# Eight transformer stages in one launch: in the SwiGLU mixtures the gate and up products run two experts ahead of the down product, and the second expert's weights are split on ScalarE and GpSimd

## The chip, the cores and the metric

The kernel runs on all 8 cores of one Trainium2 chip. Each core has five engines with queues of their own: TensorE (PE in the rows, its weight loads PEld), VectorE (DVE), ScalarE (ACT), GpSimd (POOL) and SyncE (SP, which issues the DMAs here). They work in the order in which instructions stand in their queues, and wait for each other by semaphores. The metric is the device time in microseconds (us) of the slowest core, from one launch to its end. The cores don't exchange data: two cores share one of four batch entries, both compute all of it up to the last layer, and each writes one half.

## What is computed

A chain of four layers on x of shape (4, 512, 128), float32. Only the last layer is touched by the change. It is a mixture of SwiGLU experts, an attention, and the same mixture again:

```python
def _swiglu(x, wg, wu, wd):
    return jax.nn.silu(x @ wg) * (x @ wu) @ wd
xf = x.reshape(-1, H)                                   # H = 128, hidden 256
xn = (xf - mu) * jax.lax.rsqrt(var + LN_EPS) * ln_scale + ln_bias
probs = jax.nn.softmax(xn @ gate_w.T, axis=-1)          # 8 experts
tk_probs, tk_idx = jax.lax.top_k(probs, 2)
tk_probs = tk_probs / (jnp.sum(tk_probs, axis=-1, keepdims=True) + EPS)
w = jnp.sum(tk_probs[..., None] * onehot, axis=1)       # onehot of tk_idx
out = _swiglu(xf, sWg, sWu, sWd)                        # the shared expert
for e in range(8):
    out = out + w[:, e:e + 1] * _swiglu(xf, Wg[e], Wu[e], Wd[e])
# in the layer, the input of the mixture is layernorm(x):
x = x + 0.5 * L3_ffn(layernorm(x))
x = x + L3_attn(layernorm(x))
x = x + 0.5 * L3_ffn(layernorm(x))
```

## The kernel before

Nothing is scheduled by a tool: the order on each engine is that in which its method of a class (`pe`, `dve`, `act`, `pool`, `sync`) writes the instructions, one class per stage. `SwigluMoe` is one mixture. Call 0 works on 512 tokens (4 tiles of 128), call 1 on the core's own 256. All eight experts and the shared one (number 0) are computed for all tokens, so 9 experts, and each result is added to x with its weight.

For each expert e there are these steps. `up(e)` on TensorE (L736) makes gate and up products into banks 0 to 3 of PSUM: four outputs of 3 matmuls each, since `product` (L71, its matmuls are L75, L76 and L79) multiplies in two parts: weights and tokens are split into a high part (rounded to fp32r) and the rest, and high x high, rest x high and high x rest are added. `silus(e)` on ScalarE (L786) applies SiLU to banks 0 and 1, and `hidden(e)` on VectorE (L693) multiplies that with banks 2 and 3 into `h`. `down(e)` on TensorE (L759) multiplies `h` with the down weights into bank 4 or 5, and VectorE adds the result, times the token's weight, to x (L727).

The weights of an expert (384 KB in call 0) are loaded by SyncE into a ring of 4 slots (`SLOTS`). Load e for e from 4 on waits until `down(e - 4)` is done, because the slot also holds the down weights. In call 0 `split_weights` makes the two parts of an expert's gate and up weights on VectorE (L674 rounds, L676 subtracts); they are kept for call 1, which therefore splits nothing and loads the down weights alone (128 KB).

Between `up(0)` and `up(1)` stands the gate. `norm2` normalizes again, GpSimd takes the root (L218), TensorE transposes (L241), ScalarE scales (L254), TensorE makes the logits in bank 4 (L771), VectorE copies them (L702) and works out softmax, rank and weights (to L716); ScalarE's exponential in it is L793. `down(0)` waits for this through `added`, since bank 4 holds the logits and the weights are needed for the addition.

The waits that set the order around the change: `up(e)` waits until both halves of `h` of expert e - 1 are written, as they free banks 0 to 3. `hidden(e)` waits until `down(e - 2)` has read the pair of slots in `h` that it overwrites (two pairs in turn). `Norm.dve` has an argument `waiting`: what VectorE does while GpSimd takes the root.

Of the kernel before, what the change touches and what calls it, by code (L numbers as in the profile page):

```python
# [8 lines left out]
F32 = mybir.dt.float32  # L9
# [55 lines left out]
def after(eng, sem, value):  # L65

    if value > 0:
        eng.wait_ge(sem, value)
# [551 lines left out]
class SwigluMoe:  # L620
# [5 lines left out]
    def __init__(self, m, call, tiles):  # L626
        self.m, self.call, self.tiles, self.n = m, call, tiles, tiles * P
        self.s = m.sems(f"l3f{call}", "const logits exp_in exp up_ready g_ready silu h_ready y_ready added x_split "
                                      "w_high w_split load0 load1 load2 load3")
        self.loads = [self.s.load0, self.s.load1, self.s.load2, self.s.load3]  # L630
        *self.ring, self.sg, self.h, self.gw, self.tri, self.w, self.g, self.q, self.xa = m.carve(
            *[(3 * HID,)] * self.SLOTS, (2, S), (4, S), (NE,), (NE, NE), (TB, NE + 1), (TB * NE * NE,),
            (TB * NE * NE,), (S,))
        self.wh, self.wl, xh, xl = m.carve((NE + 1, 2 * HID), (NE + 1, 2 * HID), (S,), (S,), of=m.parts)
        self.xh, self.xl = xh[:, 0:self.n], xl[:, 0:self.n]
        self.norm = Norm(m, m.x, m.xn, tiles)
        self.turn = Turn(m, self.norm, [(m.xt[:, :], None, None), (xh, None, None)])
        self.norm2 = Norm(m, m.x, m.xn2, tiles, twice=True)
        self.turn2 = Turn(m, self.norm2, [(self.xa, "l3_s", "l3_b")])
# [21 lines left out]
        eng.wait_ge(self.loads[e % self.SLOTS], 16 * (e // self.SLOTS + 1))  # L661

    def pool(self, eng):
        self.norm.pool(eng)
        self.norm2.pool(eng)

    def split_weights(self, eng, e):

        s = self.s
        if self.call:  # L670
            return
        w = self.ring[e % self.SLOTS][:, 0:2 * HID]
        self.loaded(eng, e)
        eng.tensor_copy(self.wh[:, e, :], w).then_inc(s.w_high, 1)  # L674
        eng.wait_ge(s.w_high, e + 1)
        eng.tensor_tensor(self.wl[:, e, :], w, self.wh[:, e, :].bitcast(F32), ALU.subtract).then_inc(s.w_split, 1)  # L676

    def dve(self, eng, ch):
# [2 lines left out]
        self.split_weights(eng, 0)  # L681
        self.turn.wait(eng)
        eng.tensor_tensor(self.xl, m.xt[:, 0:self.n], self.xh.bitcast(F32), ALU.subtract).then_inc(s.x_split, 1)  # L683
        self.norm2.dve(eng, ch)
        self.split_weights(eng, 1)

        def hidden(e):
            eng.wait_ge(s.up_ready, e + 1)

            after(eng, s.y_ready, e - 1)  # L690
            for j in range(2):
                eng.wait_ge(s.silu, 2 * e + j + 1)
                eng.tensor_tensor(self.h[:, e % 2 * 2 + j, 0:self.n], self.sg[:, j, 0:self.n],  # L693
                                  m.bank[2 + j][:, 0:self.n], ALU.mult).then_inc(s.h_ready, 1)

        hidden(0)

        eng.wait_ge(s.const, 32)
        eng.wait_ge(s.logits, 1)
# [16 lines left out]
        ch.link(eng.memset(self.w[:, 0:nt, 0:1], 0.5))  # L716
        eng.sem_inc(s.added, 1)
        for e in range(NE + 1):
            if e + 2 <= NE:
                self.split_weights(eng, e + 2)  # L720
            if e < NE:
                hidden(e + 1)

            eng.wait_ge(s.y_ready, e + 1)
            eng.wait_ge(s.added, e + 1)
            for t in range(nt):
                last = eng.scalar_tensor_tensor(out=m.x[:, t, :], in0=m.bank[4 + e % 2][:, t * P:t * P + P],  # L727
                                                scalar=self.w[:, t, e:e + 1], in1=m.x[:, t, :], op0=ALU.mult,
                                                op1=ALU.add)
            last.then_inc(s.added, 1)  # L730
        eng.wait_ge(s.added, NE + 2)

    def pe(self, eng):
        m, s, nt = self.m, self.s, self.tiles

        def up(e):  # L736
            if self.call == 0:
                eng.wait_ge(s.w_split, e + 1)

            after(eng, s.h_ready, 2 * e)  # L740
            for half, bank in ((0, 0), (1, 2)):
# [9 lines left out]
        def down(e):  # L751
            self.loaded(eng, e)
            eng.wait_ge(s.h_ready, 2 * e + 2)

            eng.wait_ge(s.added, max(e, 1))
            w = self.ring[e % self.SLOTS][:, 2 * HID:3 * HID].rearrange("p (a n) -> p a n", a=2)
            for t in range(nt):
                for a in range(2):
                    last = eng.matmul(m.bank[4 + e % 2][:, t * P:t * P + P],  # L759
                                      self.h[:, e % 2 * 2 + a, t * P:t * P + P], w[:, a, :], start=(a == 0),  # L760
                                      stop=(a == 1))
# [1924 lines left out]
```

## Time and profile before

| | us |
|---|---|
| median of 3 runs | 967.74 (966.13 to 983.73) |
| the profiled execution's own time | 968.7 |
| span of its slowest core (5) | 966.8 |
| spans of the others | 949.8 to 963.2 |

Of the page for core 5:

| engine | busy us | share of the span |
|---|---|---|
| TensorE, matmuls | 798.5 | 83% |
| VectorE | 554.0 | 57% |
| ScalarE | 440.4 | 46% |
| GpSimd | 328.6 | 34% |

Call 0 of the mixture runs from about 794.6 to 850.7 us of the span, the attention to about 927, call 1 to the end. The shares above are means over all four layers. TensorE's clock has two levels, 2.4 GHz (granted clock 1.00) and 1.2 GHz (0.50). In a row of the timeline the first number is the start in us from the span's start, the second the length; a number in brackets is how long the engine had been idle before, and what ended that.

### The profile page before, as it was taken

To read this page: it belongs to the slowest core of one execution; us is meant where nothing else is said; L and a number is where in the kernel's file an instruction comes from. 1 tells how busy PE (TensorE), PEld (TensorE's weight loads), DVE (VectorE), ACT (ScalarE), POOL (GpSimd) and SP (SyncE) were. 2 spreads that over 40 slices of the span, in tenths; PEclk is the share of its full clock that TensorE was granted. 3 is DMA by queue.
4 is the path that set the end of the run, shared out by engine and by line. 5 is a ranking of instruction groups with operands and counts; after the bars stand their busy time and mean duration, and the time that the engine had idled before them with its cause. 6 is when DMAs were issued, how large, how long until landed. Compare 5 with 4: busy or idle time off the path is not lost. (4 is left out here: it accounts for less than half of the span.)

```text
span 966.8 us, 14320 instructions; the slowest of 8 cores (949.8 to 966.8 us)
## 1 busy us (share of the span) xinstructions
PE 798.5 (83%) x4727; PEld 563.2 (58%) x4727; DVE 554.0 (57%) x1494; ACT 440.4 (46%) x991; POOL 328.6 (34%) x395
## 2 busy tenths in 40 slices
PE   4766667658879898888879889998789988987978
PEld 2324444435658633555568657756567756854767
DVE  4544544434444376455444468858578857756854
ACT  2444544433067303455377376626286603216742
POOL 1023333333033163333523297504198500002510
PEclk9656767766879999899989999998999998988999
DMA  8395777760121240000130312010132102200001
GB/s 262 118 263 176 219 204 212 193 183 2 29 104 45 66 142 0 1 2 1 46 112 22 125 55 83 25 40 2 47 126 76 40 5 82 64 3 1 2 24 34
DMA packets 57259, 78.23 MB, mean 81 GB/s; under 512 B 5585, under 2 KB 41441, under 8 KB 56930
## 3 DMA queue, kind: packets, MB, share of 16 engines
q1 hardware_dynamic: 57186, 77.31, 26.6%
q8 instruction: 39, 0.64, 0.3%
q14 instruction: 34, 0.28, 0.1%
HBM read 57.25 MB, written 20.05 MB: 80 GB/s over the span
## 5 line engine op out<-in xcount | busy, mean ns | idle before, releaser
L1244 ACT ACTIVATE arena<-arena,small 128x512 f32<-128x512 f32 (+3 forms) x160 | 104.6, 654 | 199.6 <-DVE small L1232 199.0
L75 PE MATMUL bank<-parts 128*128 128x512 f32 (+1 forms) x346 | 143.0, 413 | 25.7 <-ACT arena L601 9.5
L1209 POOL TENSOR_SCALAR arena<-arena,small 128x512 f32<-128x512 f32 (+3 forms) x160 | 99.7, 628 | 152.8 <-DVE small L1254 152.6
L158 PE MATMUL bank<-idle 128*128 128x512 f32 x284 | 110.2, 494 | 41.4 <-ACT arena L1286 34.5
L1274 PE MATMUL bank<-mats,arena 128*128 128x128 f32 x544 | 105.8, 322 | 36.3 <-POOL arena L1209 24.0
L79 PE MATMUL bank<-parts 128*128 128x512 f32 (+1 forms) x346 | 135.1, 390 | 0.0
L76 PE MATMUL bank<-parts 128*128 128x512 f32 (+1 forms) x346 | 135.1, 390 | 0.0
L1232 DVE CUSTOM_DVE_ANT_0 arena<-bank,arena 128x512 f32<-128x512 f32 (+3 forms) x128 | 74.4, 583 | 80.6 <-PE bank L1219 80.6
L1274 PEld LDWEIGHTS bank<-mats,arena 128*128 128x128 f32 x544 | 76.8, 163 | 63.0 <-POOL arena L1209 29.0
L158 PEld LDWEIGHTS bank<-idle 128*128 128x128 f32 x284 | 61.5, 220 | 71.1 <-ACT arena L1286 42.9
L75 PEld LDWEIGHTS bank<-parts 128*128 128x128 f32 x346 | 67.3, 195 | 52.4 <-issue 24.1
L218 POOL TENSOR_TENSOR rstd<-var,mhalf 128x4 f32<-128x4 f32 (+1 forms) x15 | 14.6, 973 | 181.5 <-DVE var L202 181.5
L79 PEld LDWEIGHTS bank<-parts 128*128 128x128 f32 x346 | 67.4, 195 | 14.3 <-DVE parts L683 0.7
L1288 DVE COPY arena<-bank 128x512 f32<-128x512 f32 (+2 forms) x80 | 46.1, 578 | 50.8 <-PE bank L1274 50.6
L76 PEld LDWEIGHTS bank<-parts 128*128 128x128 f32 x346 | 67.6, 195 | 10.9 <-issue 1.0
L887 POOL TENSOR_TENSOR parts<-arena,parts 128x256 fp32r<-128x256 f32 x68 | 53.3, 787 | 31.8 <-ACT parts L879 31.8
L460 POOL TENSOR_TENSOR parts<-arena,parts 128x256 fp32r<-128x256 f32 (+1 forms) x32 | 35.0, 1108 | 77.0 <-ACT parts L453 77.0
L1306 PE MATMUL bank<-arena 128*32 128x128 f32 (+1 forms) x1088 | 61.1, 330 | 0.0
L1128 ACT ACTIVATE arena<-bank 128x512 f32<-128x512 f32 x68 | 40.8, 600 | 39.3 <-PE bank L79 39.2
L1306 PEld LDWEIGHTS bank<-arena 128*32 128x32 f32 (+1 forms) x1088 | 44.2, 140 | 22.7 <-issue 20.8
L1555 POOL TENSOR_TENSOR arena<-arena 128x512 f32<-128x512 f32 x16 | 20.3, 1271 | 103.4 <-DMA arena<-shift 103.4
L601 ACT ACTIVATE arena<-bank,arena 128x512 f32<-128x512 f32 x64 | 42.4, 678 | 25.7 <-PE bank L79 25.6
(327 smaller groups left out, 1468.4 us busy)
## 6 DMA issues: line engine op xcount, KB each, us to landing
shift<-arena SPq DMA_DIRECT2D x16, 1024.0 KB, 5.5
arena<-in_l_w SPq DMA_DIRECT2D x68, 192.0 KB, 3.5
arena<-in_l_w SPq DMA_DIRECT2D x16, 514.0 KB, 5.0
arena<-shift SPq DMA_DIRECT2D x24, 256.0 KB, 8.1
arena<-shift SPq DMA_DIRECT2D x8, 768.0 KB, 8.4
arena<-shift SPq DMA_DIRECT2D x8, 512.0 KB, 8.5
arena<-shift SPq DMA_DIRECT2D x4, 1024.0 KB, 9.1
arena<-in_l_w SPq DMA_DIRECT2D x9, 384.0 KB, 3.1
```

The source lines that it names most:

```text
L75: pe.matmul(out, wh, xh, start=start, stop=False)
L76: pe.matmul(out, wl, xh, start=False, stop=False)
L79: return pe.matmul(out, wh, xl, start=False, stop=stop)
L158: pe.matmul(bank[:, :], self.idle[:, 0:P], self.idle[:, :], start=True, stop=True)
L601: eng.activation(h[:, slot, :], m.bank[2 * which + j][:, :], ACT.Gelu, bias=self.ring[e % self.SLOTS][:, c:c + 1]).then_inc(done, 1)
L887: eng.tensor_tensor(self.wl[:, k, :], self.both(p), self.wh[:, k, :].bitcast(F32), ALU.subtract).then_inc(self.s.w_split, 1)
L1209: eng.tensor_scalar(sc, sc, self.at(self.rc, i), 1.0, ALU.mult, ALU.mult).then_inc(s.scaled, 1)
L1232: eng.tensor_tensor_reduce(self.slot(self.sc, i), self.banks[i % len(self.banks)][:, 0:self.width(i)], self.extra(n, q), self.factor(n), 3 ...
L1244: eng.activation(sc, sc, ACT.Exp, scale=-1.0, bias=self.at(self.stats, i), accum_out=self.at(self.sums, i)).then_inc(s.exp, 1)
L1274: last = eng.transpose(bank[:, k * P:k * P + P], sc[:, k * P:k * P + P], self.m.mat("ident"))
L1288: eng.tensor_copy(dst, src).then_inc(s.copied_dve, 1)
L1306: ins = eng.matmul(self.bank_of(j)[self.rows(n), q * P:q * P + P], self.v(n, k), pt[:, k * P:k * P + P], start=first and k == 0, stop=last ...
```

## The change

It has two parts.

The products `up` are made two experts ahead of `down` instead of one: `up(0)` and `up(1)` stand ahead of the gate's transposes, and in the loop `up(e + 2)` stands ahead of `down(e)`. `h` gets a third pair of slots, and `hidden(e)` waits for `down(e - 3)`. VectorE's and ScalarE's orders follow: the product of expert 0 stands within the second norm, that of expert 1 and its activations ahead of the logits' copy and the exponential, and in the loop the split and the product of one expert later stand ahead of the addition.

The weights of expert 1 are split by ScalarE (the rounding, ahead of its first activations) and GpSimd (the subtraction, between its two roots) in call 0. The ring keeps its 4 slots.

```diff
@@ __init__
         *self.ring, self.sg, self.h, self.gw, self.tri, self.w, self.g, self.q, self.xa = m.carve(
-            *[(3 * HID,)] * self.SLOTS, (2, S), (4, S), (NE,), (NE, NE), (TB, NE + 1), (TB * NE * NE,),
+            *[(3 * HID,)] * self.SLOTS, (2, S), (6, S), (NE,), (NE, NE), (TB, NE + 1), (TB * NE * NE,),
@@ pool
         self.norm.pool(eng)
+        if self.call == 0:
+            eng.wait_ge(s.second_high, 1)
+            eng.tensor_tensor(self.wl[:, 1, :], self.both(1), self.wh[:, 1, :].bitcast(F32),
+                              ALU.subtract).then_inc(s.second_split, 1)
         self.norm2.pool(eng)
@@ dve
-        self.norm2.dve(eng, ch)
-        self.split_weights(eng, 1)
 
         def hidden(e):
             eng.wait_ge(s.up_ready, e + 1)
 
-            after(eng, s.y_ready, e - 1)
+            after(eng, s.y_ready, e - 2)
...
-        hidden(0)
+        self.norm2.dve(eng, ch, lambda: hidden(0))
+        self.split_weights(eng, 2)
+        hidden(1)
...
         for e in range(NE + 1):
+            if e + 3 <= NE:
+                self.split_weights(eng, e + 3)
             if e + 2 <= NE:
-                self.split_weights(eng, e + 2)
-            if e < NE:
-                hidden(e + 1)
+                hidden(e + 2)
@@ pe
         up(0)
+        up(1)
         self.turn2.pe(eng)
...
         for e in range(NE + 1):
-            if e < NE:
-                up(e + 1)
+            if e + 2 <= NE:
+                up(e + 2)
             down(e)
@@ act
         self.turn.act(eng)
+        if self.call == 0:
+            self.loaded(eng, 1)
+            eng.activation(self.wh[:, 1, :], self.both(1), ACT.Copy).then_inc(s.second_high, 1)
         silus(0)
         self.turn2.act(eng)
+        silus(1)
...
-        for e in range(1, NE + 1):
+        for e in range(2, NE + 1):
             silus(e)
```

The order on TensorE in call 0 of the kernel before, from the last output of `up(0)` (bank3) over the gate's transposes (xn2) and logits (128x8) to the first output of `up(1)`:

```order
L79 MATMUL bank3<-parts 128x512
L241 MATMUL bank6<-mats,xn2 128x128 x2
L241 MATMUL bank7<-mats,xn2 128x128 x2
L771 MATMUL bank4<-arena 128x8 x4
L75 MATMUL bank0<-parts 128x512
```

The same place after the change, from the last two outputs of `up(1)`, which now stand ahead of the transposes (L783 is the logits' line there):

```order
L79 MATMUL bank2<-parts 128x512
L75 MATMUL bank3<-parts 128x512
L76 MATMUL bank3<-parts 128x512
L79 MATMUL bank3<-parts 128x512
L241 MATMUL bank6<-mats,xn2 128x128 x2
L241 MATMUL bank7<-mats,xn2 128x128 x2
L783 MATMUL bank4<-arena 128x8 x4
L75 MATMUL bank0<-parts 128x512
```

The 12 matmuls of `up(1)` have moved from behind the logits to ahead of the transposes; the bank0 row behind the logits now belongs to `up(2)`.

VectorE in call 0 of the kernel before, from the variance of the second norm to the logits' copy: normalization (xn2), split of expert 1 (CAST and TENSOR_TENSOR into parts), product of expert 0 (bank2, bank3):

```order
L202 TENSOR_SCALAR var<-mv 128x4
L209 TENSOR_SCALAR xn2<-x,mv,rstd 128x128 x4
L674 CAST parts<-arena 128x512
L676 TENSOR_TENSOR parts<-arena,parts 128x512
L693 TENSOR_TENSOR arena<-arena,bank2 128x512
L693 TENSOR_TENSOR arena<-arena,bank3 128x512
L702 COPY gate0<-bank4 128x32
```

The same place after the change (the split is L682 and L684, the product L699, the copy L710):

```order
L202 TENSOR_SCALAR var<-mv 128x4
L699 TENSOR_TENSOR arena<-arena,bank2 128x512
L699 TENSOR_TENSOR arena<-arena,bank3 128x512
L209 TENSOR_SCALAR xn2<-x,mv,rstd 128x128 x4
L682 CAST parts<-arena 128x512
L684 TENSOR_TENSOR parts<-arena,parts 128x512
L699 TENSOR_TENSOR arena<-arena,bank2 128x512
L699 TENSOR_TENSOR arena<-arena,bank3 128x512
L710 COPY gate0<-bank4 128x32
```

The product of expert 0 now stands ahead of the normalization, the split is that of expert 2, and the product of expert 1 stands ahead of the logits' copy.

VectorE after the change behind the gate, from the weights of the gate (MEMSET) on: the first turns of the loop. The rows read as in the kernel before, where L716, L674, L676, L693 and L727 stand in the same pattern:

```order
L724 MEMSET arena 128x4
L682 CAST parts<-arena 128x512
L684 TENSOR_TENSOR parts<-arena,parts 128x512
L699 TENSOR_TENSOR arena<-arena,bank2 128x512
L699 TENSOR_TENSOR arena<-arena,bank3 128x512
L735 SCALAR_TENSOR_TENSOR x<-bank4,arena,x 128x128 x4
L682 CAST parts<-arena 128x512
L684 TENSOR_TENSOR parts<-arena,parts 128x512
```

What moved is which expert a row belongs to: the first split here is that of expert 3 (before: 2), the product that of expert 2 (before: 1), the addition that of expert 0 as before, and the split behind it that of expert 4 (before: 3), the first whose slot is loaded a second time.

## Rows read from the trace of the kernel before

**Rows 1.** Windows, core 5: stretch, length, busy time per engine, granted clock, DMA share, GB/s

```profile
807.60:811.00 3.40, 3.40 (x10) 2.72 (x10) 2.52 (x10) 2.35 (x4) 0.00 (x0) 0.50 0.01 2
...
815.50:845.00 29.50, 29.25 (x177) 25.98 (x178) 21.75 (x53) 8.17 (x14) 0.00 (x0) 1.00 0.23 68
```

**Rows 2.** Timeline, core 5, one expert of call 0: start, us, engine, line, operation, count [idle before]

```profile
820.27 0.48 PE L75 MATMUL bank<-parts 128*128 128x512 f32 x1
...
822.87 0.40 PE L79 MATMUL bank<-parts 128*128 128x512 f32 x1
...
823.11 1.95 PE L759 MATMUL bank<-arena 128*128 128x128 f32 x16
823.30 1.28 DVE L693 TENSOR_TENSOR arena<-arena,bank 128x512 f32<-128x512 f32 x2 [0.57 <-PE bank L79]
...
824.81 0.48 PE L75 MATMUL bank<-parts 128*128 128x512 f32 x1
...
826.14 0.41 DVE L674 CAST parts<-arena 128x512 fp32r<-128x512 f32 x1
...
826.59 0.69 DVE L676 TENSOR_TENSOR parts<-arena,parts 128x512 fp32r<-128x512 f32 x1
```

**Rows 3.** Timeline, core 5, the gate stretch of call 0

```profile
800.57 0.50 PE L75 MATMUL bank<-parts 128*128 128x512 f32 x1 [1.14 <-ACT parts L252]
...
803.47 0.39 PE L79 MATMUL bank<-parts 128*128 128x512 f32 x1
...
807.95 0.19 DVE L702 COPY gate<-bank 128x32 f32<-128x32 f32 x1 [0.69 <-PE bank L771]
...
813.32 1.91 PE L759 MATMUL bank<-arena 128*128 128x128 f32 x15 [0.16 <-DVEq L717]
...
815.75 0.47 PE L75 MATMUL bank<-parts 128*128 128x512 f32 x1 [0.41 <-DVE arena L693]
```

**Rows 4.** Timeline, core 1, the same gate stretch of call 0

```profile
790.18 0.95 PE L241 MATMUL bank<-mats,xn 128*128 128x128 f32 x4 [0.58 <-DVE xn L209]
...
793.01 0.19 DVE L702 COPY gate<-bank 128x32 f32<-128x32 f32 x1
...
798.38 3.59 PE L759 MATMUL bank<-arena 128*128 128x128 f32 x16 [2.21 <-DVEq L717]
```

**Rows 5.** Timeline, core 5, call 1 (half the tokens)

```profile
934.23 0.28 PE L79 MATMUL bank<-parts 128*128 128x256 f32 x1
...
935.35 0.44 PE L241 MATMUL bank<-mats,xn 128*128 128x128 f32 x2 [0.84 <-DVE xn L209]
...
937.22 0.17 DVE L702 COPY gate<-bank 128x16 f32<-128x16 f32 x1 [1.15 <-PE bank L771]
...
941.74 1.13 PE L759 MATMUL bank<-arena 128*128 128x128 f32 x8 [3.10 <-DVEq L717]
...
951.52 0.38 PE L75 MATMUL bank<-parts 128*128 128x256 f32 x1
...
954.06 0.38 PE L75 MATMUL bank<-parts 128*128 128x256 f32 x1
```

**Rows 6.** Loads behind another and their landing; ACT and POOL groups by form; timeline, core 5

```profile
797.47 1.37 SPq L658 DMA_DIRECT2D arena<-in_l_w  x3
...
arena<-in_l_w SPq DMA_DIRECT2D x1, 384.0 KB, 4.3
...
L453 ACT ACTIVATE parts<-arena 128x512 fp32r<-128x512 f32 x16 | 9.8, 615 | 0.0
...
L460 POOL TENSOR_TENSOR parts<-arena,parts 128x512 fp32r<-128x512 f32 x16 | 21.0, 1310 | 14.0 <-ACT parts L453 14.0
...
801.83 1.29 ACT L786 ACTIVATE arena<-bank 128x512 f32<-128x512 f32 x2 [1.31 <-PE bank L79]
...
802.72 1.01 POOL L218 TENSOR_TENSOR rstd<-var,mhalf 128x4 f32<-128x4 f32 x1 [5.50 <-DVE var L202]
```

**Rows 7.** Weight loads of call 0 issued singly: count, size, median us to landing

```profile
arena<-in_l_w SPq DMA_DIRECT2D x5, 384.0 KB, 3.1
```

More of the change, by code:

```diff
@@ L628, in __init__ @@
         self.s = m.sems(f"l3f{call}", "const logits exp_in exp up_ready g_ready silu h_ready y_ready added x_split "
-                                      "w_high w_split load0 load1 load2 load3")
+                                      "w_high w_split second_high second_split load0 load1 load2 load3")
         self.loads = [self.s.load0, self.s.load1, self.s.load2, self.s.load3]
         *self.ring, self.sg, self.h, self.gw, self.tri, self.w, self.g, self.q, self.xa = m.carve(
-            *[(3 * HID,)] * self.SLOTS, (2, S), (4, S), (NE,), (NE, NE), (TB, NE + 1), (TB * NE * NE,),
+            *[(3 * HID,)] * self.SLOTS, (2, S), (6, S), (NE,), (NE, NE), (TB, NE + 1), (TB * NE * NE,),
             (TB * NE * NE,), (S,))
@@ L663, in pool, with both @@
     def pool(self, eng):
+        s = self.s
         self.norm.pool(eng)
+        if self.call == 0:
+            eng.wait_ge(s.second_high, 1)
+            eng.tensor_tensor(self.wl[:, 1, :], self.both(1), self.wh[:, 1, :].bitcast(F32),
+                              ALU.subtract).then_inc(s.second_split, 1)
         self.norm2.pool(eng)
+    def both(self, e):
+        return self.ring[e % self.SLOTS][:, 0:2 * HID]
     def split_weights(self, eng, e):
@@ L671, in split_weights @@
             return
-        w = self.ring[e % self.SLOTS][:, 0:2 * HID]
+        w, nth = self.both(e), e if e > 1 else e + 1
         self.loaded(eng, e)
         eng.tensor_copy(self.wh[:, e, :], w).then_inc(s.w_high, 1)
-        eng.wait_ge(s.w_high, e + 1)
+        eng.wait_ge(s.w_high, nth)
         eng.tensor_tensor(self.wl[:, e, :], w, self.wh[:, e, :].bitcast(F32), ALU.subtract).then_inc(s.w_split, 1)
@@ L683, in dve @@
         eng.tensor_tensor(self.xl, m.xt[:, 0:self.n], self.xh.bitcast(F32), ALU.subtract).then_inc(s.x_split, 1)
-        self.norm2.dve(eng, ch)
-        self.split_weights(eng, 1)
         def hidden(e):
             eng.wait_ge(s.up_ready, e + 1)
-            after(eng, s.y_ready, e - 1)
+            after(eng, s.y_ready, e - 2)
             for j in range(2):
                 eng.wait_ge(s.silu, 2 * e + j + 1)
-                eng.tensor_tensor(self.h[:, e % 2 * 2 + j, 0:self.n], self.sg[:, j, 0:self.n],
+                eng.tensor_tensor(self.h[:, e % 3 * 2 + j, 0:self.n], self.sg[:, j, 0:self.n],
                                   m.bank[2 + j][:, 0:self.n], ALU.mult).then_inc(s.h_ready, 1)
-        hidden(0)
+        self.norm2.dve(eng, ch, lambda: hidden(0))
+        self.split_weights(eng, 2)
+        hidden(1)
         eng.wait_ge(s.const, 32)
@@ L737, in up @@
             if self.call == 0:
-                eng.wait_ge(s.w_split, e + 1)
+                if e == 1:
+                    eng.wait_ge(s.second_split, 1)
+                else:
+                    eng.wait_ge(s.w_split, e if e else 1)
             after(eng, s.h_ready, 2 * e)
@@ L759, in down @@
                     last = eng.matmul(m.bank[4 + e % 2][:, t * P:t * P + P],
-                                      self.h[:, e % 2 * 2 + a, t * P:t * P + P], w[:, a, :], start=(a == 0),
+                                      self.h[:, e % 3 * 2 + a, t * P:t * P + P], w[:, a, :], start=(a == 0),
                                       stop=(a == 1))
```

## The prediction

> **What bounds the kernel now.** The change touches only the two `SwigluMoe` calls of the last layer, so I read the trace there: first the windows of each stretch, then the timeline of one expert in the steady part, then the timeline from the first product to the first down product, on the slowest core (5) and on core 1. The profiled execution took 968.7 us; the median of the runs is 967.74, 1.0 lower, so a change is worked out against 968.7 and its difference is then laid on the median.
>
> From expert 2 on, TensorE is the bound of call 0: it is busy 29.25 of 29.50 us at a granted clock of 1.00, the 2.4 GHz level [rows 1]. One expert there takes 824.81 - 820.27 = 4.54 us: `up` 823.11 - 820.27 = 2.84 and `down` 824.81 - 823.11 = 1.70 [rows 2]. VectorE follows: the hidden product (L693) begins 0.43 after the last matmul of `up` begins and takes 1.28, so it ends at 824.58, and the next `up`, which waits for it, starts at 824.81 when `down` has been issued. So the product has 0.2 us of slack and no more. The split of a later expert's weights takes 1.14 (826.14 to 826.59 + 0.69) and lies in the time left on VectorE [rows 2].
>
> Ahead of the first down product it is not TensorE's work that binds but the gate: tokens, logits, softmax and rank on VectorE. From the logits' copy to `down(0)` are 813.32 - 807.95 = 5.37 us [rows 3], and 798.38 - 793.01 = 5.37 on core 1 [rows 4]. On core 5 `up(1)` ran at half clock (0.50, the 1.2 GHz level) [rows 1] and filled that time, so TensorE waited only 0.16 us; on core 1 it waited 2.21 [rows 4]. In call 1, with half the tokens, it waits 3.10 us [rows 5]. These waits are what a second `up` can fill.
>
> **The change part by part.** Core 5's clock times are used throughout, at full clock first.
>
> 1. *The second split on ACT and POOL.* ACT's copy is bounded by its groups of the same form: 0.615 us, and POOL's subtraction 1.31 [rows 6]. It has to wait for load 1: issued at 797.47, 4.3 to land, so 801.8. The copy is done at 802.4. The two SiLU activations behind it on ACT began at 801.83 and take 1.29 [rows 6]; they now end at 803.7. VectorE's product cannot begin before 803.47 + 0.43 = 803.9 [rows 2, 3], and needs the second activation only at 804.5: hidden, with 0.8 to spare. POOL is free at 803.8 instead of 802.7, its reciprocal root (1.01) [rows 6] ends at 804.8, and VectorE comes to it only at 805.2: hidden, with 0.4 to spare. Cost 0. With that cover gone (a load 1 us later) it would be 0.2 to 0.6. VectorE is freed of 1.14 us, which was not on the end.
>
> 2. *`up(1)` ahead of the gate's tokens.* The product of expert 0 now runs from 803.9 to 805.18, and `up(1)`, which needs its banks, from about 805.3 to 808.16. Only then do the transposes of the gate's tokens come. On core 1, at full clock, from transposes to logits' copy took 793.01 - 790.18 = 2.83 [rows 4]: 810.99 here. But ACT makes the gate's tokens first and expert 1's two activations after them (about 809.7 to 811.0), and the product of expert 1 now stands ahead of the logits' copy on VectorE; its second half starts at 811.05 and takes 0.64. The copy comes at 811.7, and `down(0)` 5.37 later at 817.1, where it was 813.32 [rows 3]: **+3.75**. Queued behind it are every down product and every addition to x.
>
> 3. *What that buys.* `up(2)` is done in the wait, from 811.9 to 814.7. Behind `down(0)` the code is as before: a split and a product on VectorE, then the next `up`, 815.75 - 813.32 = 2.43 after `down(0)` [rows 3]. After it one `up` fewer is left, 2.84. Call 0 up to here: 3.75 - 2.84 = **+0.9**. Bounds: at best nothing but the wait of core 1 is filled, -2.2; at worst the whole 3.75 is paid.
>
> 4. *The steady part.* Being one further ahead changes nothing in TensorE's 4.54 us, which it had full. The product frees its banks no earlier, as it follows its own `up`. The third pair of slots in `h` has nothing to save: `down` did not wait for it.
>
> 5. *The split one expert further ahead, with the same four slots.* This is the term I take to be the largest. Load e + 4 may start only when `down(e)` is done, and took 3.1 us to land [rows 7]. Before, its split stood two experts later on VectorE, nine us on, and the load was hidden. Now `split_weights(e + 4)` is the very next thing after the addition of expert e, and the product of expert e + 3 is queued behind it, for which `up(e + 4)` waits. From the start of `down(e)` to the start of `up(e + 4)` are 1.95 (`down`) + 3.1 + 1.14 + 1.28 [rows 2, 7] and about 0.2 for the hand-overs = 7.7. After `up(e + 4)` comes `down(e + 2)`, 2.84 later: two experts in 10.5 us at least, against 9.08 now. `up(4)`, `up(6)` and `up(8)` are held. Started at `down(0)`: up(4) 7.7, up(6) 18.2, up(8) 28.7, and without the loads up(8) would be at 2.43 + 5 x 4.54 = 25.1. **+3.6**. Bounds: 0 if VectorE finds each load landed; with a landing of 4.3, as of the load behind another [rows 6], three times 1.2 more: +7.2. I take 3.1, since here too each is issued singly.
>
> 6. *Call 1.* No splits, and its loads (only the down weights) are needed by `down` alone: part 5 does not apply. The product of expert 0 starts 0.3 after 934.23 and takes about half of 1.28; `up(1)` begins at 935.4 and takes 1.5 (2.53 for an expert [rows 5], less about 1.0 for `down`). The transposes move from 935.35 to 936.9, and with ACT's and VectorE's detour of 0.4 the whole chain by 1.95, none of it hidden, since TensorE waits 3.10 for the gate there [rows 5]. `down(0)` goes from 941.74 to 943.7. One `up` fewer behind it, 1.55: **+0.4**. Bounds -1.5 and +1.95.
>
> 7. *The clock.* TensorE now waits 1.4 us ahead of `up(1)`, 1.0 and 0.9 around the gate's matmuls, and 2.4 ahead of `down(0)`. On core 1 a wait of 2.21 was followed by a `down(0)` of 3.59 us at half clock in place of 1.95 [rows 2, 4]. Of these 1.64 the wait for VectorE behind `down(0)` hides 0.7. I take **+1.0**; bounds 0 (it stays up) and +3.3 (`up(1)` at half clock as well, which is 2.4 longer: its 12 matmuls took 2.84 at full clock).
>
> Sum: 0.9 + 3.6 + 0.4 + 1.0 = +5.9 on 968.7, and on the median 967.74 + 5.9 = **973.7 us**. That is 0.6%.
>
> A rule of the Trainium skill speaks against the change (TensorE: Matmul & The Clock Gate, section "A second HAM failure mode: psum-queue depth-cycling"): short, frequent waits between groups of matmuls that cycle through banks can make the clock go down and up again over and over. By it the sum would be that of the third rival below. The trace of before does not show it: through waits of 0.2 us per expert the granted clock stayed 1.00 [rows 1].
>
> **The rivals.**
>
> *The loads don't hold (0.13).* VectorE finds the loads landed when it comes to the split, because TensorE behind `down(0)` is slowed by something else first. For it: 3.1 is a median, and the split before the loop's first load has landed long ago. Against it: a load would have to land within 1.7 us, 3.1 less the 1.4 that two experts lose [rows 7]. Time: 973.7 - 3.6 = 970.1.
>
> *Faster (0.07).* `up(2)` fills the gate's wait (2.21 on core 1, 3.10 in call 1) [rows 4, 5] and the gate itself is not later, because the slowest core's path to `down(0)` is set by something else than the transposes' place. Then call 0 gains 2.2 and call 1 1.55, and nothing is lost on the way: 967.74 - 3.8 = 964.0; with the loads held all the same, 967.6. It decides at one point: `down(0)` no later after the first `up` than the 12.75 us (813.32 - 800.57) [rows 3] of before. TensorE works in order, and the transposes stand behind `up(1)`, which speaks against it.
>
> *The clock falls in the rhythm (0.12).* TensorE waits about 1.4 us once per two experts in part 5. If after each of three such waits one `up` runs at half clock, its 12 matmuls cost 2.4 more each time (2.84 at full clock, about 5.2 at half): +7.2, so 980.9; if all five experts do, it is 987 and more. For it: core 1's slow `down(0)` after a wait [rows 4]. Against it: 1.4 of 10.5 us is little, and a wait of 0.84 us in call 1 [rows 5] left the clock up.
>
> *The forecast (0.68).* Both held terms as above.
>
> **How the numbers follow.** Forecast 0.68, loads hidden 0.13, clock 0.12, faster 0.07. The forecast's own range is 971 to 977, by the clock's 0 to 3.3. The range for 8 in 10 takes in the case of hidden loads and leaves out most of the clock rival and the faster one: 969.5 to 979.0. What a measurement of this kernel can tell from no change is taken as 2%, 19 us: no case but the upper end of the clock rival reaches it. Faster by over 2%: 0.01; within 2%: 0.96; slower by over 2%: 0.03.
>
> **What the profile after would show.** Right: in call 0, from the first matmul of `up(0)` to the first of `down(0)` 16.5 us instead of 12.75; waits of VectorE's L682 for the weight loads, about 1.5 us each; `up(4)`, `up(6)`, `up(8)` late by 0.7 to 1.5 and the pair of experts at 10.5 us instead of 9.08; in call 1 `down(0)` 11.2 us after `up(0)`'s first matmul instead of 9.2, with TensorE waiting about 3 us all the same. Wrong: no wait of VectorE for a load; `down(0)` at its old distance; ACT waiting for load 1 with the first product late by more than 0.3. A granted clock of 0.50 within the steady part would give the time to the clock rival.

## The result, and the profile after

The changed kernel took 979.67 us (median; 973.5 to 994.51), the kernel before 971.08 over eleven runs, the three of the table above among them: ratio 1.0099, 95% interval 1.0071 to 1.0128. Against the 2% that a measurement of this kernel can tell it is no change, and a small loss in sign. The forecast was 973.7 with 979.0 as the upper end, so the time lies 0.7 above the range. The profiled execution took 973.5, where the one of before took 968.7.

Timeline of the changed kernel, core 7 (its slowest), the gate stretch of call 0, which answers to [rows 3, 4]:

```profile
802.46 0.47 PE L75 MATMUL bank<-parts 128*128 128x512 f32 x1 [1.17 <-ACT parts L252]
...
804.34 0.17 DVE L202 TENSOR_SCALAR var<-mv 128x4 f32<-128x4 f32 x1
804.52 1.29 POOL L668 TENSOR_TENSOR parts<-arena,parts 128x512 fp32r<-128x512 f32 x1 [5.43 <-ACT parts L803]
805.76 1.01 POOL L218 TENSOR_TENSOR rstd<-var,mhalf 128x4 f32<-128x4 f32 x1
805.79 1.28 DVE L699 TENSOR_TENSOR arena<-arena,bank 128x512 f32<-128x512 f32 x2 [1.28 <-PE bank L79]
806.99 1.11 DVE L209 TENSOR_SCALAR xn<-x,mv,rstd 128x128 f32<-128x128 f32 x4
807.22 0.47 PE L75 MATMUL bank<-parts 128*128 128x512 f32 x1 [1.47 <-DVE arena L699]
...
810.06 0.60 PE L241 MATMUL bank<-mats,xn 128*128 128x128 f32 x4
...
813.29 0.18 DVE L710 COPY gate<-bank 128x32 f32<-128x32 f32 x1
...
818.65 3.62 PE L770 MATMUL bank<-arena 128*128 128x128 f32 x16 [2.16 <-DVEq L725]
...
825.07 0.43 DVE L682 CAST parts<-arena 128x512 fp32r<-128x512 f32 x1 [1.64 <-DMA arena<-in_l_w]
```

The product of expert 0 (L699, 805.79) comes first, then `up(1)` (807.22), and only then the gate's transposes (L241, 810.06). From the logits' copy to `down(0)` are 818.65 - 813.29 = 5.36 us, as before (5.37): the chain is as long as it was and starts later. The last row is the new wait for a weight load. VectorE's waits by line on this core from 800 to 862 us (total us, times, longest):

```profile
DVE parts L682 <- DMA arena<-in_l_w: 9.3, 6, 2.1
```

One of the six (0.92) is for load 0, as before; the other five, 1.35 to 2.09 each, stand in the loop and are new.

Windows of core 7, for [rows 1] (the steady part) and for `down(0)`:

```profile
818.65:822.00 3.35, 3.35 (x16) 3.35 (x17) 2.26 (x4) 0.00 (x0) 0.00 (x0) 0.50 0.00 0
825.00:851.10 26.10, 23.68 (x141) 20.47 (x140) 16.93 (x40) 6.00 (x10) 0.00 (x0) 1.00 0.21 62
```

TensorE was busy 29.25 of 29.50 us; now it is 23.68 of 26.10, at the 2.4 GHz level (1.00) all the same. `down(0)` ran at 1.2 GHz (0.50). Call 1 on this core, for [rows 5]:

```profile
942.66 0.38 PE L241 MATMUL bank<-mats,xn 128*128 128x128 f32 x2
...
944.72 0.17 DVE L710 COPY gate<-bank 128x16 f32<-128x16 f32 x1
...
949.40 1.13 PE L770 MATMUL bank<-arena 128*128 128x128 f32 x8 [2.85 <-DVEq L725]
950.28 0.36 PE L75 MATMUL bank<-parts 128*128 128x256 f32 x1
...
952.81 0.38 PE L75 MATMUL bank<-parts 128*128 128x256 f32 x1
```

I divide the span at VectorE's statistics of the norms (L197), which open call 0, the attention and call 1; call 1 is taken to the start of the last addition to x, and some 4 us follow it. The figures of before are means over the eight cores of the first profile, those of the changed kernel over the 24 cores of three profiles (the first, e4 and e10). The profiles of e0, e2, e3, e7 and e8 come from slow executions, in which the cores of one die took over 1% longer than those of the other, so none of them enters these means.

| us | before | changed | difference |
|---|---|---|---|
| start of call 0 | 785.2 | 790.8 | +5.6 |
| call 0 | 56.01 | 61.48 | +5.47 |
| within it, start to `down(0)` | 18.08 | 22.69 | +4.61 |
| attention | 76.59 | 76.47 | -0.1 |
| call 1 | 35.52 | 35.04 | -0.48 |
| span, mean of the cores | 957.3 | 967.8 | +10.5 |

So the two calls cost **+5.0 us** (4.5 if only the first profile of each kernel is taken). The start of call 0 is no cost of the change: the code ahead of it is the same in all 17 profiles here, and its mean over the cores lies anywhere from 784.3 to 799.1; in the first two profiles it is 785.2 and 785.8. The medians say 8.6, and the ratio's interval 7 to 12. What the runs say of that gap stands in the next section.

### The profile page after: what moved, and what is told of

It is laid out like the page before. It is cut to its first block and busy times, and to the rows that moved or that the text cites. A ratio compares the mean times of both kernels' runs of the same rounds, so it can differ in the third digit from the quotient of the medians.

```text
span 971.4 us, 14320 instructions; the slowest of 8 cores (955.3 to 971.4 us)
## 1 busy us (share of the span) xinstructions
PE 802.0 (83%) x4727; PEld 564.7 (58%) x4727; DVE 555.5 (57%) x1492; ACT 440.5 (45%) x992; POOL 328.7 (34%) x396
## 5 line engine op out<-in xcount | busy, mean ns | idle before, releaser
L158 PE MATMUL bank<-idle 128*128 128x512 f32 x284 | 109.1, 490 | 43.6 <-ACT arena L1302 36.8
L1290 PEld LDWEIGHTS bank<-mats,arena 128*128 128x128 f32 x544 | 76.6, 162 | 56.6 <-POOL arena L1225 22.4
L218 POOL TENSOR_TENSOR rstd<-var,mhalf 128x4 f32<-128x4 f32 (+1 forms) x15 | 14.6, 973 | 181.1 <-DVE var L202 181.1
L1322 PE MATMUL bank<-arena 128*32 128x128 f32 (+1 forms) x1088 | 60.3, 328 | 0.0
L1571 POOL TENSOR_TENSOR arena<-arena 128x512 f32<-128x512 f32 x16 | 20.3, 1270 | 94.4 <-DMA arena<-shift 94.3
```

Source lines behind the costliest of these rows:

```text
L158: pe.matmul(bank[:, :], self.idle[:, 0:P], self.idle[:, :], start=True, stop=True)
L1290: last = eng.transpose(bank[:, k * P:k * P + P], sc[:, k * P:k * P + P], self.m.mat("ident"))
L1322: ins = eng.matmul(self.bank_of(j)[self.rows(n), q * P:q * P + P], self.v(n, k), pt[:, k * P:k * P + P], start=first and k == 0, stop=last ...
```

## The experiments

Means over the eight cores of each profile, in us; "ratio" is to the kernel before on the same chip.

| run | `down(0)` after the start | call 0 | call 1 | ratio (95%) |
|---|---|---|---|---|
| before, first profile | 18.08 | 56.01 | 35.52 | |
| changed, first profile | 22.37 | 61.15 | 34.88 | 1.0099 (1.0071 to 1.0128) |
| e0 before, unchanged | 18.40 | 57.54 | 35.54 | 0.9928 (0.9874 to 0.9982) |
| e8 before, unchanged | 18.32 | 56.39 | 35.54 | 1.0070 (0.9996 to 1.0143) |
| e4 changed | 22.65 | 61.44 | 35.04 | 1.0099 (1.0055 to 1.0143) |
| e10 changed | 23.06 | 61.84 | 35.20 | 1.0102 (1.0000 to 1.0205) |
| e1 five slots | 22.77 | 58.70 | 34.91 | 1.0064 (1.0014 to 1.0113) |
| e2 split only | 20.15 | 59.70 | 35.58 | 1.0025 (0.9973 to 1.0077) |
| e3 waits filled | 23.22 | 61.16 | 34.38 | 1.0086 (1.0014 to 1.0158) |
| e5 five slots, split on VectorE | 22.43 | 57.60 | 35.21 | 0.9994 (0.9949 to 1.0040) |
| e7 opening only | 22.18 | 60.76 | 38.12 | 1.0041 (0.9999 to 1.0084) |
| e6 gate first | 22.33 | 56.30 | 34.15 | 0.9892 (0.9823 to 0.9961) |
| e9 gate first again | 22.00 | 56.48 | 34.52 | 1.0105 (1.0010 to 1.0201) |
| e11 before, five slots | 18.41 | 58.17 | 35.92 | 1.0064 (1.0002 to 1.0126) |
| e12 as e5, filled ahead of `up(0)` | 22.16 | 58.44 | 35.25 | none |
| e13 as e6, filled ahead of `up(0)` | 21.81 | 56.83 | 34.20 | none |
| e14 before, filled ahead of `up(0)` | 18.05 | 56.01 | 35.57 | 1.0059 (0.9972 to 1.0147) |

**e1: one more weight slot, so that no load waits for a down product.**

```diff
-    SLOTS = 4
+    SLOTS = 5
```

> The changed kernel with a ring of 5 slots in place of 4, so that load e + 5 waits for down(e) and is needed no earlier than load e + 4 was in the kernel before. Load theory: VectorE's waits for weight loads in call 0 (9.3 us in all, 6 of them) fall to those of the first two loads, the down products come every 4.54 us again from down(1) on, and call 0 is 3.6 us shorter than in the changed kernel (61.2 to 57.6 from the first norm to the attention's). Ratio to the kernel before about 1.001 by the profiles, 1.006 if the remaining 4 us of the runs are real. Rival (the gate's delay or the clock makes the loss): call 0 stays above 60 us.

VectorE's waits on core 0 from 812 to 850 us, then its down products:

```profile
DVE arena L699 <- PE bank L79: 4.6, 6, 1.6
DVE x L735 <- PE bank L770: 4.6, 9, 0.7
DVE xn L209 <- POOL rstd L218: 1.1, 1, 1.1
```

```profile
817.37 1.95 PE L770 MATMUL bank<-arena 128*128 128x128 f32 x16
821.91 1.95 PE L770 MATMUL bank<-arena 128*128 128x128 f32 x16
826.45 1.95 PE L770 MATMUL bank<-arena 128*128 128x128 f32 x16
```

No wait for a load is left, and the downs come every 4.54 us. On core 7 of the changed kernel they come 5.53 and 4.86 apart:

```profile
824.88 1.95 PE L770 MATMUL bank<-arena 128*128 128x128 f32 x16
830.41 1.95 PE L770 MATMUL bank<-arena 128*128 128x128 f32 x16
835.27 1.95 PE L770 MATMUL bank<-arena 128*128 128x128 f32 x16
```

From `down(1)` to `down(6)` are 22.70 on cores 0 to 3 of e1 (23.5 to 24.3 on the other four, by a granted clock of 0.81, see below) and 26.1 to 26.2 by the mean in each of the three profiles of the changed kernel: the loads cost **+3.4**.

**e2: the split alone.** The order of before, with expert 1's weights split on ScalarE and GpSimd.

```diff
...
+            self.loaded(eng, 1)
+            eng.activation(self.wh[:, 1, :], self.both(1), ACT.Copy).then_inc(s.second_high, 1)
```

> The kernel before with only expert 1's weights split by ScalarE and GpSimd; the order of up, down and the gate is untouched. Theory: hidden, call 0 stays at 56.0 us from norm to norm (within 0.5), ratio 1.000. The split it takes from VectorE (1.14 us) stood behind the second norm and ahead of the product of expert 0, so up(1) may start up to 0.3 us earlier where it waited for the product. Rival: the copy on ScalarE, which waited 1.3 to 1.9 us for load 1 in the changed kernel, delays the SiLU and the gate: call 0 longer by 0.5 to 1.

`down(0)` came at 19.5 to 20.6 on the eight cores, 2.1 later than in the first profile of before by the mean, 2.0 by that of cores 0 to 3 alone. Timeline of core 3:

```profile
790.75 1.30 DVE L202 TENSOR_SCALAR var<-mv 128x4 f32<-128x4 f32 x1
793.17 1.12 DVE L209 TENSOR_SCALAR xn<-x,mv,rstd 128x128 f32<-128x128 f32 x4 [1.12 <-POOL rstd L218]
```

```profile
790.73 1.29 POOL L668 TENSOR_TENSOR parts<-arena,parts 128x512 fp32r<-128x512 f32 x1 [5.25 <-ACT parts L801]
792.13 1.01 POOL L218 TENSOR_TENSOR rstd<-var,mhalf 128x4 f32<-128x4 f32 x1
```

GpSimd's root (L218) waits for its subtraction, and on three cores VectorE's small L202 is held by that subtraction as well: 1.30 us in place of 0.17. The Trainium skill (SBUF — State Buffer, section "Who interferes with whom") says that VectorE and GpSimd share a port pair that one instruction locks; this row agrees. The gate's transposes come 1.4 later by the mean; the rest up to `down(0)` goes with `up(1)`, which ran at half clock nearly throughout on all eight cores (4.6 to 4.8 us from its first matmul to its last; before 2.6 to 4.8). The rest of call 0's excess here goes with the granted clock of 0.81 (below), on all eight cores.

**e3: idle matmuls in the waits**, 5 ahead of `up(1)` and 8 between `up(2)` and `down(0)` (2 and 11 in call 1).

```diff
         up(0)
+        m.keep_busy(eng, m.bank[6], 5 if self.call == 0 else 2)
         up(1)
...
+            if e == 0:
+                m.keep_busy(eng, m.bank[6], 8 if self.call == 0 else 11)
             down(e)
```

> The changed kernel with matmuls on the idle tile in TensorE's waits: 5 (call 1: 2) ahead of up(1) and 8 (call 1: 11) between up(2) and down(0), about as long as the waits there. Clock theory: down(0) of call 0 takes 2 us on all cores instead of 3.4 to 3.6 on five of eight, call 0 shorter by about 1 us, call 1 at 34.2 us on all cores (now 34.2 on five, 35.5 to 36.7 on three). Ratio 0.001 to 0.002 below that of the changed kernel. Rival: the fillers end late and delay up(1) or down(0): down(0) later than 22.0 us after the first norm began. The load waits stay.

Timeline of core 2:

```profile
811.39 1.98 PE L158 MATMUL bank<-idle 128*128 128x512 f32 x8
813.70 2.02 PE L770 MATMUL bank<-arena 128*128 128x128 f32 x16 [0.33 <-DVEq L725]
```

`down(0)` takes 2.0 on every core, where it took 3.0 to 3.7 on 16 of the 24 cores of the changed kernel. What that costs is seen on its 16 cores whose `down(0)` came at the usual moment: call 0 is 60.0 to 60.5 on the six with a fast `down(0)` and 61.1 to 61.8 on the ten with a slow one. The four cores of e3 whose `down(0)` came on time have 59.8 to 60.3. On cores 0, 1 and 7 `up(2)` and the idle matmuls behind it ran partly at a lower clock and made `down(0)` later (25.7, 24.6, 23.1), so nothing is won in call 0 by the mean. In call 1 it is: 34.2 on seven of eight cores, 34.38 by the mean, where the changed kernel has 35.04.

**e7: the changed opening with the loop of before** (one expert ahead).

```diff
-            if e + 2 <= NE:
-                up(e + 2)
+            if 0 < e < NE:
+                up(e + 1)
```

> The changed kernel's opening (up(1) ahead of the gate's tokens, split on ACT and POOL) with the loop of the kernel before: up(2) stands behind down(0), one expert ahead from there, four slots. If the opening's cost is the gate's delay, as the prediction's step 2 has it: down(0) 22.2 us after the stage's first norm, nothing bought back, so call 0 +3.6 to +3.9 over before (59.7), no wait of VectorE for a load, downs every 4.54 us; ratio 1.004 to 1.006 with call 1 +1.5 less what a full clock gives back. If the loop is what costs: down(0) at 22.2, and call 0 at 57 or less.

Core 4, down products:

```profile
817.61 3.75 PE L770 MATMUL bank<-arena 128*128 128x128 f32 x16 [5.98 <-DVEq L725]
824.23 1.95 PE L770 MATMUL bank<-arena 128*128 128x128 f32 x16
828.77 1.95 PE L770 MATMUL bank<-arena 128*128 128x128 f32 x16
```

`down(0)` stands at 22.2 (+4.1), nothing is bought back, TensorE waits 5.98 us for it, and every core pays. Call 1 shows the same: 38.1 against 35.5. The gate's delay is the cost of the opening, and `up(2)` in the wait is what gives part of it back.

**e6 and e9: the gate first.** Five slots, split on VectorE, `up(1)` behind the gate's logits; the product of expert 1 stands behind the rank on VectorE. Both have the same code.

```diff
         up(0)
-        up(1)
         self.turn2.pe(eng)
...
         last.then_inc(s.logits, 1)
+        up(1)
```

> Five slots; on TensorE up(0), the gate's transposes and logits, and only then up(1) and up(2), which fill the wait for softmax and rank. If the gate's delay behind up(1) is what the earlier ups cost, as the prediction's step 2 says: down(0) 18 to 19 us after the stage's first norm, where it was 17.8 to 18.7 before and 22.2 after; up to 2.2 us of TensorE's wait filled, less 1.4 by which VectorE's split and product come in between; call 0 55 us (before 56), call 1 34 (before 35.5), ratio 0.997 to 1.000. If running two experts ahead costs by itself, by its buffers, its clock or the loop behind: down(0) as early, but call 0 57 us or more, ratio 1.004 or more.

> The order with the gate first again, since only three undisturbed executions of it stood in the comparison. By its stages (call 0 55.4 to 56.9, call 1 33.3 to 34.7 us, together 1 us less than before) the ratio is 0.998 to 1.000; if the first comparison's 0.9892 was real and lies elsewhere, 0.993 or less.

Core 4 of e6:

```profile
786.60 0.95 PE L241 MATMUL bank<-mats,xn 128*128 128x128 f32 x4 [0.63 <-DVE xn L209]
...
789.18 0.47 PE L75 MATMUL bank<-parts 128*128 128x512 f32 x1
...
795.28 0.47 PE L75 MATMUL bank<-parts 128*128 128x512 f32 x1 [1.52 <-DVE arena L695]
...
798.12 1.95 PE L764 MATMUL bank<-arena 128*128 128x128 f32 x16
```

`down(0)` follows two full ups with no wait ahead of it. I had expected it at 18 to 19; it came at 21.5 on this core and at 22.3 by the mean, since `up(1)` and `up(2)` now fill the stretch, `up(1)` largely at half clock (window 789.10 to 793.20: 0.58). In return `up(1)` and `up(2)` are done by then. The two calls together took 90.5 (e6) and 91.0 us (e9), against 91.5 in the first profile of before and 91.6 in e14: the one order here whose calls are shorter, by 0.5 to 1.1, and all of that in call 1. The two ratios, 0.9892 and 1.0105, exclude each other and do not confirm a gain in the time.

**e5: five slots, expert 1 split on VectorE** in the second norm's wait.

```diff
-        self.norm2.dve(eng, ch, lambda: hidden(0))
+        self.norm2.dve(eng, ch, lambda: (self.split_weights(eng, 1), hidden(0)))
```

> Five weight slots (no held loads), and expert 1's split back on VectorE in the second norm's wait, nothing of it on ACT or POOL. If the split on GpSimd holds up the norm even where a product covers it (down(0) 1.2 us late on single cores): down(0) 22 us after the stage's first norm on every core and call 0 1 us shorter on those, 56.9 on all undisturbed cores, ratio 1.000 to 1.004. If the split's place costs nothing, as the prediction's step 1 has it: no difference to the five slots alone, call 0 57 to 58.7, ratio 1.006. If VectorE's 1.14 us of splitting ahead of hidden(0) makes up(1) late instead: down(0) at 22.5 to 23 on every core.

`down(0)` stood at 22.0 to 22.2 on six cores, 23.0 and 23.7 on two. Those two waited 1.9 and 2.7 us for load 0, the others 0.9 to 1.1, and their `up(0)` began 1.0 and 1.7 late at full clock. Core 7:

```profile
813.10 0.43 DVE L678 CAST parts<-arena 128x512 fp32r<-128x512 f32 x1 [2.65 <-DMA arena<-in_l_w]
```

So a core can be late without GpSimd's split. Call 0 was 56.7 on cores 3 and 4, with `down(0)` at full clock.

**e12, e14, e13: what makes single cores late.** On 8 of the changed kernel's 24 cores `down(0)` came 23.2 to 24.3 us after the start, on the others 22.1 to 22.4. Core 6 of e10 (23.56) shows why:

```profile
798.46 0.95 PE L241 MATMUL bank<-mats,xn 128*128 128x128 f32 x4 [0.51 <-DVE xn L209]
...
801.10 0.47 PE L75 MATMUL bank<-parts 128*128 128x512 f32 x1 [1.69 <-DVE parts L684]
...
802.00 0.63 PE L75 MATMUL bank<-parts 128*128 128x512 f32 x1
```

Its `up(0)` begins at the usual moment, but runs at half clock from its second group on (0.63 a matmul, 0.39 at full), after a wait of 1.69 for the split. On the 24 cores the delay goes with it: `down(0)` comes 17.5 to 17.6 us after the first matmul of `up(0)` on the seven cores where `up(0)` ran at half clock, and 16.0 to 16.3 on the other 17. The eighth late core (core 4 of e10) began `up(0)` 1.2 us late, behind idle matmuls of its own code that took 7.61 us instead of 6.4, and ran it at full clock. Five more idle matmuls go ahead of `up(0)`:

```diff
         self.turn.pe(eng, 20)
+        m.keep_busy(eng, m.bank[5], 5 if self.call == 0 else 0)
         self.turn.wait(eng)
```

> As the five slots with the split on VectorE, plus five idle products (into a bank that no one uses then) between the first transposes and up(0) of call 0. On some cores of the changed kernel TensorE waits 1.4 to 2.1 us for split(0), up(0) runs at half clock (0.63 a product instead of 0.39) and down(0) comes 1.2 to 2 us late. If the clock in up(0) is what makes those cores late: no product of up(0) at 0.63, down(0) at 22.0 on every core but where load 0 itself is late, and then no more than 0.5 later than the load. If the late load alone is the cause: the same cores late by 1.2 us or more with up(0) at 0.39.

> The same five idle products in the kernel before, where the gate's tokens do not wait for up(0)'s product. By this reading up(0)'s clock is nearly hidden there: down(0) stays at 17.8 to 18.7 us, call 0 55.5 to 56.5 on undisturbed cores, no change over 0.5 us. If up(0)'s clock costs the kernel before as much as the changed one, call 0 gets shorter by 0.5 us or more by the mean of its undisturbed cores.

> The same five idle products in the order with the gate first. If the clock in up(0) is the cause of its late cores (down(0) at 22.9 to 24.0 on four of sixteen where it is 21.5 on the others): down(0) at 21.5 to 21.8 on nearly all, call 0 55.5 on undisturbed cores; both calls together 89.5 to 90.5 us, which would be 1.5 to 2.5 below the kernel before, ratio 0.996 to 1.000. If not: as without it.

Core 3 of e12:

```profile
785.48 1.41 PE L158 MATMUL bank<-idle 128*128 128x512 f32 x5
787.29 0.47 PE L75 MATMUL bank<-parts 128*128 128x512 f32 x1 [0.40 <-DVE parts L680]
788.14 0.40 PE L75 MATMUL bank<-parts 128*128 128x512 f32 x1
```

With them `down(0)` comes at 21.8 to 22.3 on all eight cores of e12. `up(0)` ran at half clock on none of the 24 cores of e12, e13 and e14, and on 21 of the 112 cores of the other profiles. That e12 has no late core where e5 has two is no effect of the filling: no `up(0)` of e5 ran at half clock, and load 0 was late on no core of e12. In the order of before the clock in `up(0)` is nearly hidden, because the gate's tokens don't wait there for `up(0)`'s product: `down(0)` comes 12.6 us after `up(0)`'s first matmul on the five cores of e0 and e8 with a slow `up(0)`, and 11.8 to 12.75 on the cores of the first profile, none of which had one; e14 has `down(0)` at 18.05, that profile at 18.08. In the gate-first order (e13) two cores came at 20.3 and 20.6, two at 23.1 although their `up(0)` ran at full clock, and the mean moved by 0.2 to 0.5: not confirmed as a cure there. Over all executions the medians were 982.56 (e12) and 987.07 (e13) beside 987.74 of before, 4 executions each, too few for an interval.

**e0, e4, e8, e10, e11: how far the time itself can be trusted.**

> The kernel before, unchanged, against itself: a control for the 9 us by which the medians differ, where the two profiles differ by 4.8. If the layer's own steps are all there is, the spans of the eight cores (957.3 on the mean in the profile before, 963 to 965 after) come out near 957 here and the ratio is 1.000 within 0.3%. If the slowest core is mostly a matter of luck with the clock in the layers ahead, the mean span stays at 957 to 960 while the slowest core scatters by 10 us from run to run.

> The changed kernel, unchanged, beside the kernel before on the same chip, to see how its time and its stages repeat. My reading of the two profiles (the stages explain about +4.5 us, the rest of the medians' 9 is scatter between executions): ratio 1.004 to 1.007, call 0 near 61.2 us on cores with an undisturbed clock, call 1 34.2 on most cores. The rival, that the change costs 9 us and the profile was a lucky execution: ratio 1.008 or more, and a call 0 of 63 us or more, or an attention stage longer than 76.4.

> The kernel before against itself. Over nine comparisons the ratio of the medians and the sum of the two calls' stage times of the profile differed by -9 to +5 us, with both signs. If that is scatter between executions: an unchanged kernel shows a ratio up to 0.5% off 1 here too, with the two calls at 56 and 35.5 us. If it comes from the program's shape: a ratio within 0.1% of 1.

> The changed kernel a third time on another stretch of runs: if its 9 us are real although its two calls show only 4.5 to 5, the ratio is 1.009 to 1.011 again and the layers ahead of them are longer in its profile than in the unchanged kernel's of the same batch. If the rest was scatter: ratio 1.004 to 1.007, the start of the last layer's first call within 5 us of the unchanged kernel's by the mean of the cores.

> The kernel before with five weight slots in place of four. Its loads land long before their splits, so by the prediction's step 5 the slot buys nothing here: call 0 56 us, downs every 4.54 us, ratio 0.997 to 1.003. If the slot itself speeds the rhythm up or slows it (other addresses, loads at other moments), call 0 differs by a microsecond or more.

The unchanged kernel got 0.9928, with an interval that misses 1 by 0.2%, and 1.0070, whose interval takes 1 in. Five slots in the kernel before change nothing in its order, and got 1.0064. So a single comparison scatters by some 0.7%, 7 us, to either side. Three comparisons of the changed kernel agree on 1.010, the third with an interval that reaches down to 1.0000; the plain medians of all executions differ by 8.6, 4.4 and 1.1 us in the three. The kernel before itself had a median of 971.08 in the first and of 984 to 991 in the later ones, which ran on four chips. The profiles put the change at +5.0 in the two calls. Where the other 4 to 5 us of the ratio would lie, no profile shows, and it stays open whether they exist: the layers ahead of call 0, which the change does not touch, scatter by 15 us between profiles.

## Why the prediction was wrong, point by point

**The miss itself.** 979.67 is 6.0 above 973.7 (the sum as written gives 973.64). Of these, 3.3 are the base: the same kernel before gave 967.74 in the three runs shown, and 971.08 over eleven. The other 2.7 are the change: 8.6 by the medians, where the forecast had +5.9. The traces do not find them, as the two calls cost +5.0 there, less than forecast and not more. The failed step is that "its difference is then laid on the median" and that the range took in costs of the change alone: three runs don't fix a median to 3 us here. Laid on 971.08, the same terms give 977.0 and the same range ends at 982.3, above the measured time. That the terms come out within 1 us of the traces is in part luck: step 2 was 0.9 too small, and steps 6 and 7 were each 0.9 too large.

**Step 1, the split at no cost: right in place, with less to spare.** GpSimd's subtraction ended at 805.81 and the root at 806.77, under the product, behind which VectorE came to the norm at 806.99. The spare was 0.2, not 0.4, since load 1 landed later than forecast: ScalarE waited for it on all 24 cores (0.4 to 2.9 us, 1.4 on core 7). Without that cover (e2) it costs 1.4 at the transposes and 2.1 at `down(0)`, where I had allowed 0.2 to 0.6.

**Step 2, the gate's delay, +3.75: right as a mechanism, undersized.** On core 7, from `up(0)` (802.46) to `down(0)` are 16.2 us, forecast 16.5. But the 12.75 of before was core 5's, where `up(1)` at half clock had held `down(0)` back; the other seven cores of that profile have 11.8 to 12.1. In e7 and on the changed kernel's 16 cores without a late opening the delay is +4.1. The mean is +4.6, since on a third of the cores `up(0)` ran at half clock (seven cores) or began late (one), which adds 1.0 to 2.1. Before, half clock in `up(0)` was hidden, as e0 and e8 show. I had read the cover (`up(0)` beside the second norm) and not priced its loss.

**Step 3, one up fewer, -2.84: right.** With the loads free and `down(0)` at full clock, call 0 is 56.9 to 57.0 in e1 and 56.7 in e5, where the three like cores of before (0, 2 and 4) had 55.5 to 55.7: +1.0 to +1.5. The delay of 4.1 less 2.84 is 1.3.

**Step 4, nothing in the steady part: right** for the two orders as such (4.54 in e1 and e7).

**Step 5, the held loads, +3.6: right**, 3.4 measured. Two experts took 10.4 on core 7 (its down products stand at 824.88 and 835.27), forecast 10.5. The waits of VectorE, forecast at about 1.5 each, are there on every core (0.9 to 2.6). The first rival (loads hidden) is out.

**Step 6, call 1, +0.4: wrong in sign**, measured -0.48. The chain moved by 1.88, as forecast (1.95). What I missed is the clock that came back. Windows of before, core 5, and of the changed kernel, core 7, both from `down(0)` on:

```profile
941.70:944.00 2.30, 2.26 (x15) 2.29 (x16) 1.36 (x4) 0.38 (x1) 0.00 (x0) 0.74 0.06 13
944.00:947.50 3.50, 3.50 (x23) 3.50 (x23) 1.36 (x4) 0.76 (x3) 0.00 (x0) 0.68 0.11 34
```

```profile
949.40:952.00 2.60, 2.60 (x22) 2.60 (x23) 1.36 (x4) 0.74 (x2) 0.00 (x0) 1.00 0.16 43
952.00:956.00 4.00, 4.00 (x33) 3.71 (x32) 2.69 (x8) 0.75 (x3) 0.00 (x0) 1.00 0.13 38
```

Before, the 3.10 us of idle TensorE were followed by 5.8 us with a mean granted clock of 0.74 and 0.68; with two ups ahead, the wait of 2.85 was not, on 15 of 24 cores, and call 1 is 34.2 to 34.3 there. The other nine have 35.5 to 36.8. With idle matmuls in the wait (e3) seven of eight cores have 34.2.

**Step 7, the clock, +1.0: right in size on a core, counted too often.** From `down(0)` to `down(1)` are 6.2 to 6.3 us on the 16 cores whose `down(0)` ran slow and 5.2 to 5.3 on the other eight, so it costs 1.0. But four of the eight cores of the first profile of before had the slow `down(0)` already (core 1's is in [rows 4]). By the mean the step is 5.90 where before had 5.76: +0.1. The third rival, by the rule of the Trainium skill that I had weighed (TensorE: Matmul & The Clock Gate, section "A second HAM failure mode: psum-queue depth-cycling"), is out: through those five waits the granted clock stayed 1.00 (the window 825.00:851.10 above), and on none of the 24 cores did it fall to 0.50 between `down(1)` and the end of call 0. The trace of before could say little on it: the "waits of 0.2 us per expert" were VectorE's spare time, while TensorE was idle for 0.25 us in all of its 29.50.

**The sum.** Call 0 by these terms: 4.6 - 2.84 + 3.4 + 0.1 = 5.3, measured 5.47. With call 1 at -0.5 the whole is 4.8, measured 5.0.

## What to carry to other kernels

A product moved ahead of a long dependent chain fills a wait, but delays the chain by its whole length plus whatever it waited for itself; in e6, with the chain's inputs first and the product behind them, the two calls were 1.1 us shorter than before instead of 5.0 longer (0.5 in its repetition, e9). When work is looked ahead by one more step, count the buffers of everything it needs: four slots served one expert ahead, two ahead wanted five (3.4 us). And measure the kernel before against itself before a range is drawn around a few microseconds.

## What the runs showed of the hardware that was not expected

**A granted clock of 0.81.** Windows of the kernel before with five slots (e11), core 0, and of the unchanged kernel (e0), core 5:

```profile
832.00:862.00 30.00, 30.00 (x163) 27.14 (x162) 19.40 (x46) 6.13 (x11) 0.00 (x0) 0.81 0.14 41
```

```profile
836.00:838.00 2.00, 2.00 (x12) 1.69 (x11) 1.08 (x4) 1.11 (x2) 0.00 (x0) 1.00 0.48 178
843.00:845.00 2.00, 2.00 (x16) 1.97 (x15) 1.15 (x3) 0.00 (x0) 0.00 (x0) 0.81 0.00 2
```

A down product takes 2.31 there instead of 1.95, and an expert 5.29 instead of 4.54. In call 0 it came on 6 of 8 cores in e0, all 8 in e2, and none in the first profile of before; on none of the 24 cores of the changed kernel. The last says less than it seems: in the first two profiles and in e4 to e7 it is nowhere in the program, five slots or four. Where it appears at all, call 0 of the orders with TensorE fully busy has it on 4 to 8 cores of each profile, and the two profiles with held loads (e10 and e3) on none, though both have it in the layers ahead. That the waits for the loads kept it away is likely by this, not shown. Neither of the clock's two levels gives 0.81. The Trainium skill (TensorE: Matmul & The Clock Gate, section "Seeing it yourself") states a third, 13/16 or 1.95 GHz, which takes a whole die once three of its cores run dense matmuls. The figure agrees. The whole die does not: it came here on two neighbouring cores at a time, as on cores 0 and 1 of e0 for 15.1 us of call 0, in which cores 2 and 3 never had it. It is one source of the scatter between executions (in e11 six cores had it in call 0, which took 58.17; in the first profile of before, without it, 56.01).

**A short VectorE instruction held by GpSimd** for the whole of its instruction (1.30 in place of 0.17, e2; 1.04 and 1.06 on two cores of e4).
